# Two heads scored back to back, and x loaded in 256-column pieces, in an attention and Hadamard-FFN layer

## The chip, the cores and the metric

One Trainium2 chip, all 8 cores, one program. A core computes 2048 rows of the output: core c works on batch c // 2 and on four of its eight 512-row blocks (a low, two middle and a high one, so that the causal work is alike). The cores exchange nothing. The metric is the device time of the slowest core, in microseconds.

## The reference

```python
# x: (4, 4096, 2048) f32; 16 heads of 128
q = x @ W_Q + b_Q;  k = x @ W_K + b_K;  v = x @ W_V + b_V        # per head
p = softmax(causal(q k^T / sqrt(128)));  z = p v
x = layernorm(x + z W_O + b_O)
h = fwht(silu(x W1^T) * (x W3^T))        # hidden size 8192, Walsh-Hadamard transform
x = layernorm(x + h W2^T)
```

## The kernel before

`build()` emits five blocks, with hand-placed semaphores between the engines and a barrier after each block.

- "p0": x is cast to bf16 and transposed in DRAM into `xof` (own 2048 columns) and `xbf` (the batch's 4096 columns); half of the Hadamard transform is folded into W2.
- "att", the block that changes: 8 groups of two heads.
- "wo": output projection and first layernorm. "fa": W1 and W3 with silu. "fb": W2 and second layernorm.

A group of "att" has two stages. Its **projections** take x in column blocks: `load_xcols` (L346) queues on POOL 12 loads of 2 MB ([128 x 16 x 512] bf16) into two buffers `xcol0/1`: 4 of `xof` for Q, 8 of `xbf` for K and V. The Q loop takes the four blocks tq in pairs: 64 matmuls of 512 columns (L426), one bump of semaphore `s_pq` per pair, and DVE then moves 4 PSUM banks to `Q2` (L436). The K/V loop has for each of the 8 blocks kc 32 matmuls of 512 columns for K (L454) and 64 of 256 columns for V (L464), and one bump of `s_pk`. A load waits until the matmuls on its buffer are counted: in the K/V loop that is the block two earlier, so a load runs beside the block between.

Its **attention** goes head by head, and in a head through 4 slots s of 512 queries with nj = 8, 16, 24, 32 key tiles. For every four key tiles PE writes 4 banks of scores (L576), ACT takes all 4 banks in one exp of 128x2048 into `PT` (L585), and PE may write the banks again only after it: one batch, 40 in a group. DVE multiplies the last 8 key tiles by the causal mask (L595). Then p times v ("AV", L532): 4 x nj matmuls of 129 columns (the last column is the row sum). The AV matmuls of slot s-1 are dealt out between the score batches of slot s, 9 to 13 after each; those of the head's last slot come alone. PT is indexed by s % 2. DVE divides by the row sum (L547, L550) and SP issues a DMA transpose of each 128x128 result (L558); before it writes `z_sb` again, DVE waits for the transpose that read it.

On the same POOL and SP queues `conv_w13` (L380 to L395) converts W1 and W3 to bf16 for "fa": 16 pieces a group, loaded by POOL (L385) and stored by SP (L391) over two buffers. POOL reaches them only after the group's last x load is issued, and SP reaches the first transpose of the group only after the 16th store. Then POOL queues the next group's weights and its first two x blocks.

```python
                        elif i < 4:
                            wait_tok = (SEM("s_pq"), 2 * g + 1)
                        elif i < 6:
                            wait_tok = (SEM("s_pq"), 2 * g + 2)
                        else:
                            wait_tok = (SEM("s_pk"), 8 * g + (i - 6) + 1)
```

Of the kernel before, what the change touches and what calls it, by code (L numbers as in the profile page):

```python
# [9 lines left out]
BF16 = mybir.dt.bfloat16  # L10
# [4 lines left out]
S = 4096  # L15
# [92 lines left out]
def DR(lst):  # L108
    lst.append(lambda e: e.drain())


def build(dump=None, phases=("p0", "att", "wo", "fa", "fb")):
# [36 lines left out]
    with contextlib.ExitStack() as ctx:  # L149
# [137 lines left out]
        if "att" in phases:  # L287
            with contextlib.ExitStack() as actx:
# [4 lines left out]
                PT = [A(nc.sbuf_tensor("PT0", [128, 24 * 512], BF16)),  # L293
                      A(nc.sbuf_tensor("PT1", [128, 32 * 512], BF16))]
# [3 lines left out]
                xcol = [A(nc.sbuf_tensor(f"xcol{i}", [128, 8192], BF16)) for i in range(2)]  # L298
# [22 lines left out]
                xcol_v = [xcol[i].ap().rearrange("p (c t) -> p c t", c=16) for i in range(2)]  # L321

# [23 lines left out]
                def load_xcols(g):  # L346
                    toks = []
                    for i in range(12):
                        gi = g * 12 + i
                        bi = gi % 2  # L350
                        wait_tok = None
                        if i < 2:
                            if g >= 1:
                                wait_tok = (SEM("s_pk"), 8 * (g - 1) + (7 + i))
                        elif i < 4:
                            wait_tok = (SEM("s_pq"), 2 * g + 1)
                        elif i < 6:
# [3 lines left out]
                        if i < 4:  # L361
                            src = xof_v[:, :, i * 512:(i + 1) * 512]
                        else:
                            kc = i - 4
                            src = xbf_v[:, :, kc * 512:(kc + 1) * 512]
# [43 lines left out]
                for g in range(NG):  # L409
# [6 lines left out]
                    for tqp in range(2):  # L416
                        for tq in (2 * tqp, 2 * tqp + 1):
                            gi = g * 12 + tq
                            bi = gi % 2
                            W(q.pe, *x_toks[tq])  # L420
                            for h in range(2):
                                bank = (tq % 2) * 2 + h
                                if tokA[bank] is not None:
                                    W(q.pe, *tokA[bank])
                                for c in range(16):
                                    q.pe.append(lambda e, par=par, h=h, c=c, bi=bi, tq=tq, bank=bank: e.matmul(  # L426
                                        pb[bank][:], WQb[par][:, (h * 16 + c) * 128:(h * 16 + c + 1) * 128],
                                        xcol[bi][:, c * 512:(c + 1) * 512],
                                        start=(c == 0), stop=(c == 15)))
                        mv = DI(q.pe, SEM("s_pq"))  # L430
                        W(q.dve, SEM("s_pq"), mv)
                        for tq in (2 * tqp, 2 * tqp + 1):
                            for h in range(2):
                                hg = 2 * g + h
                                bank = (tq % 2) * 2 + h
                                q.dve.append(lambda e, h=h, tq=tq, hg=hg, bank=bank: e.tensor_scalar(  # L436
                                    out=Q2[:, h * T + tq * 512: h * T + (tq + 1) * 512],
                                    in0=pb[bank][:], scalar1=bqt_s[:, hg:hg + 1], scalar2=None,
                                    op0=ALU.add))
                        ev = DI(q.dve, SEM("s_pqf"))  # L440
                        for b in range(4):
                            tokA[b] = (SEM("s_pqf"), ev)

                    for kcp in range(4):
                        for kc in (2 * kcp, 2 * kcp + 1):
                            gi = g * 12 + 4 + kc
                            bi = gi % 2
                            W(q.pe, *x_toks[4 + kc])
                            for h in range(2):
# [597 lines left out]
```

How the kernel before makes its waits and increments, by code:

```python
def W(lst, sem, val):  # L97
    if val > 0:
        lst.append(lambda e, h=sem.h, v=val: e.wait_ge(h, v))
# [2 lines left out]
def DI(lst, sem):  # L102
    v = sem.bump()
    lst.append(lambda e, h=sem.h: e.drain().then_inc(h, 1))
    return v
# [62 lines left out]
        def DMA(lst, sem_name, fn, wait_tok=None):  # L168
            s = SEM(sem_name)
            if wait_tok is not None:
                W(lst, *wait_tok)
            v = s.dma()
            lst.append(lambda e, fn=fn, h=s.h: fn(e).then_inc(h, 16))
            return (s, v)
```

## Time and profile before

| | us |
|---|---|
| median of 2 runs (8480.08 and 8571.82) | 8525.95 |
| the profiled execution, its own time | 8486.26 |
| span of its slowest core, core 5 | 8484.7 |
| spans of the other cores | 8421.8 to 8460.3 |
| "att" block on core 5 (about 1117 to 4420) | 3303 |

Busy shares of the span: PE 65%, DVE 17%, ACT 12%, POOL 7%. PE is the engine to follow: in each stage one reads what ends its idle time. The timeline gives, for an engine, start, length, source line, output and inputs, count, and in brackets the idle time before and what ended it; consecutive equal instructions are one row. All five blocks follow one another, so a microsecond that the "att" block gains or loses is one of the whole.

### The profile page before, as it was taken

What the parts mean: (1) busy time and instruction counts of PE and PEld (TensorE: products, weight loads), DVE (VectorE), ACT (ScalarE), POOL (GpSimd) and SP (SyncE); (2) the same over time, 40 slices, a digit from 0 to 9 for tenths busy, and PEclk for the clock granted to TensorE, in tenths of its full rate; (3) what the DMA queues carried; (4) which work ended last, traced back from release to release, by engine and by line L of the source; (5) the groups of instructions that cost most, each with busy time, mean ns of one, the idle gap of its engine ahead of it and who ended that gap; (6) DMA issues with size and microseconds to landing.
All of it is one profiled execution on the core that took longest, in us unless ns stands there. A gap on an engine that the chain in (4) does not pass through costs nothing. (4 is left out here: it accounts for less than half of the span.)

```text
span 8484.7 us, 71755 instructions; the slowest of 8 cores (8421.8 to 8484.7 us)
## 1 busy us (share of the span) xinstructions
PE 5476.2 (65%) x27648; PEld 2638.1 (31%) x27648; DVE 1427.0 (17%) x2379; ACT 1010.7 (12%) x676; POOL 592.4 (7%) x776
## 2 busy tenths in 40 slices
PE   0023345657574747474737488888888888778787
PEld 0001123334342424242423133333333333333333
DVE  2034411221212121212123200000000000010101
ACT  0000002121213030303121011111111111000000
POOL 0001101000000000000000000000000000011011
PEclk9999997878797968787878799999999999889898
DMA  9975557272635454453624611111111111688887
GB/s 307 222 147 105 106 123 156 78 149 89 137 108 117 124 100 140 85 158 78 165 65 139 154 38 45 41 41 45 45 40 43 45 38 35 208 282 286 284 284 246
DMA packets 601221, 1081.68 MB, mean 127 GB/s; under 512 B 264128, under 2 KB 346048, under 8 KB 584384
## 3 DMA queue, kind: packets, MB, share of 16 engines
q0 software_dynamic: 236016, 538.01, 27.1%
q1 hardware_dynamic: 331024, 377.56, 16.1%
q10 hardware_dynamic: 33856, 161.51, 5.9%
q8 instruction: 236, 3.87, 0.2%
q14 instruction: 89, 0.73, 0.0%
HBM read 934.38 MB, written 234.88 MB: 138 GB/s over the span
## 5 line engine op out<-in xcount | busy, mean ns | idle before, releaser
L790 PE MATMUL psum<-Y_fm,W1b 128*128 128x512 bf16 x4096 | 1111.9, 433 | 297.2 <-DVEq L104 172.2
L915 PE MATMUL psum<-W2pb,HHc 128*128 128x512 bf16 x4096 | 922.3, 384 | 270.5 <-DMA W2pb<-w2p 228.6
L585 ACT ACTIVATE PT<-psum,expb,scl 128x2048 bf16<-128x2048 f32 x320 | 658.3, 2057 | 2374.2 <-PEq L104 2374.2
L795 PE MATMUL psum<-Y_fm,W3b 128*128 128x512 bf16 x4096 | 925.8, 379 | 0.0
L532 PE MATMUL psum<-V2e,PT 128*128 128x129 bf16 x5120 | 436.5, 253 | 574.9 <-DVEq L104 555.5
L266 PE MATMUL psum<-w2i,h64b 64*64 64x512 bf16 x512 | 241.0, 624 | 870.4 <-DVEq L104 851.4
L790 PEld LDWEIGHTS psum<-Y_fm,W1b 128*128 128x128 bf16 x4096 | 436.3, 109 | 952.6 <-issue 610.7
L576 PE MATMUL psum<-Q,K 128*128 128x512 bf16 x1280 | 431.3, 471 | 433.9 <-ACTq L104 401.1
L915 PEld LDWEIGHTS psum<-W2pb,HHc 128*128 128x128 bf16 x4096 | 395.6, 99 | 797.2 <-issue 353.8
L532 PEld LDWEIGHTS psum<-V2e,PT 128*128 128x128 bf16 x5120 | 376.7, 114 | 759.5 <-issue 759.5
L795 PEld LDWEIGHTS psum<-Y_fm,W3b 128*128 128x128 bf16 x4096 | 400.6, 98 | 483.5
L806 DVE TENSOR_TENSOR h_sb<-psum,tmp_f 128x1024 bf16<-128x1024 f32 x128 | 156.8, 1225 | 2311.8 <-ACTq L104 2311.8
L454 PE MATMUL psum<-xcol,WKb 128*128 128x512 bf16 x2048 | 470.1, 389 | 110.2 <-DMA xcol<-xbf 91.2
L464 PE MATMUL psum<-WVb,xcol 128*128 128x256 bf16 x4096 | 457.6, 273 | 0.0
L464 PEld LDWEIGHTS psum<-WVb,xcol 128*128 128x128 bf16 x4096 | 400.7, 98 | 60.1
L273 DVE CAST w2o<-psum 64x512 bf16<-64x512 f32 x512 | 317.1, 676 | 549.4 <-PEq L104 316.6
L266 PEld LDWEIGHTS psum<-w2i,h64b 64*64 64x64 bf16 x512 | 67.2, 154 | 1043.2 <-issue 1043.2
L801 ACT ACTIVATE tmp_f<-psum 128x1024 f32<-128x1024 f32 x128 | 131.1, 1024 | 2022.8 <-PEq L104 2022.8
L426 PE MATMUL psum<-xcol,WQb 128*128 128x512 bf16 x1024 | 242.7, 401 | 146.9 <-DMA xcol<-xof 141.5
L595 DVE SCALAR_TENSOR_TENSOR PT<-qmp_s,PT 128x512 bf16<-128x512 f32 x512 | 315.4, 686 | 75.7 <-ACTq L104 66.3
L674 PE MATMUL psum<-WOb,z_fm 128*128 128x512 bf16 x1024 | 240.0, 398 | 135.8 <-DMA WOb<-wo 92.4
L576 PEld LDWEIGHTS psum<-Q,K 128*128 128x128 bf16 x1280 | 139.0, 110 | 596.9 <-issue 560.7
(63 smaller groups left out, 1958.3 us busy)
## 6 DMA issues: line engine op xcount, KB each, us to landing
xcol<-xbf POOLq DMA_DIRECT2D x64, 2048.0 KB, 10.5
W2pb<-w2p POOLq DMA_DIRECT2D x256, 512.0 KB, 7.4
W2pb<-w2p SPq DMA_DIRECT2D x256, 512.0 KB, 5.3
xcol<-xof POOLq DMA_DIRECT2D x32, 2048.0 KB, 25.2
w2i<-w2t POOLq DMA_DIRECT2D x128, 256.0 KB, 4.1
xf_sb<-x_batch SPq DMA_DIRECT2D x16, 2048.0 KB, 36.7
w2p<-w2o ACTq DMA_DIRECT2D x128, 256.0 KB, 3.1
w13s<-w1t POOLq DMA_DIRECT2D x64, 512.0 KB, 7.9
```

What stands on the lines that cost most here:

```text
L266: q.pe.append(lambda e, fpar=fpar, c=c: e.matmul(pb[4 + c][0:64, :], h64b[:], w2i[fpar][:, c * 512:(c + 1) * 512], start=True, stop=True))
L273: q.dve.append(lambda e, fpar=fpar, c=c: e.tensor_copy(w2o[fpar][:, c * 512:(c + 1) * 512], pb[4 + c][0:64, :]))
L426: q.pe.append(lambda e, par=par, h=h, c=c, bi=bi, tq=tq, bank=bank: e.matmul(pb[bank][:], WQb[par][:, (h * 16 + c) * 128:(h * 16 + c + 1) ...
L454: q.pe.append(lambda e, par=par, h=h, c=c, bi=bi, bank=bank: e.matmul(pb[bank][:], WKb[par][:, (h * 16 + c) * 128:(h * 16 + c + 1) * 128], ...
L464: q.pe.append(lambda e, c=c, bi=bi, kt=kt, par=par, zbank=zbank: e.matmul(pb[zbank][:, 0:256], xcol[bi][:, c * 512 + kt * 128: c * 512 + ( ...
L532: q.pe.append(lambda e, j=j, q4=q4, h=h, zb=4 + q4, ji=ji, nj=nj, sp2=s_ % 2: e.matmul(pb[zb][:, 0:129], PT[sp2][:, j * 512 + q4 * 128: j ...
L576: q.pe.append(lambda e, h=h, j=j, s=s, bank=bank: e.matmul(pb[bank][:], K2[:, h * S + j * 128:h * S + (j + 1) * 128], Q2[:, h * T + s * 51 ...
L585: q.act.append(lambda e, jj0=jj0, sp2=s % 2: e.activation(out=PT[sp2][:, jj0 * 512:(jj0 + 4) * 512], in_=pba[:, 0:2048], func=AF.Exp, bias ...
L595: q.dve.append(lambda e, j=j, s=s, sp2=s % 2: e.scalar_tensor_tensor(out=PT[sp2][:, j * 512:(j + 1) * 512], in0=qmp_s[:, s * 512:(s + 1) * ...
L790: q.pe.append(lambda e, wpar=wpar, c=c, tq=tq: e.matmul(pb[tq % 2][:], W1b[wpar][:, c * 128:(c + 1) * 128], Y_fm[:, c * T + tq * 512:c * T ...
L795: q.pe.append(lambda e, wpar=wpar, c=c, tq=tq: e.matmul(pb[2 + tq % 2][:], W3b[wpar][:, c * 128:(c + 1) * 128], Y_fm[:, c * T + tq * 512:c ...
L915: q.pe.append(lambda e, i=i, ts2=ts2, dc=dc, bank=bank, par=par, wb=wb: e.matmul(pb[bank][:], HHc[par][:, i * 256 + ts2 * 128:i * 256 + (t ...
```

## The change

x comes in pieces of 256 columns: 24 loads of 1 MB a group, into buffers of half the size, and every 512-column block is computed as two halves. `s_pq` is now bumped once per block (4 a group instead of 2), `s_pk` once per block as before. A load i waits for the bump of the block to which load i - 2 belongs. Q and K matmuls have 256 columns, twice as many of them, writing the two halves of a bank; V matmuls stay as they are, 32 to a half. The room goes to PT: both buffers hold 32 key tiles, one for each head.

In the attention both heads go through a slot together: scores of head 0, scores of head 1, then AV of head 0 and AV of head 1, with nothing dealt out between score batches. The sizes, counts and operands of these instructions are as before.

```diff
-                PT = [A(nc.sbuf_tensor("PT0", [128, 24 * 512], BF16)),
-                      A(nc.sbuf_tensor("PT1", [128, 32 * 512], BF16))]
+                PT = [A(nc.sbuf_tensor(f"PT{i}", [128, 32 * 512], BF16)) for i in range(2)]
...
-                xcol = [A(nc.sbuf_tensor(f"xcol{i}", [128, 8192], BF16)) for i in range(2)]
+                xcol = [A(nc.sbuf_tensor(f"xcol{i}", [128, 4096], BF16)) for i in range(2)]
...
                 def load_xcols(g):
-                    for i in range(12):
-                        gi = g * 12 + i
+                    for i in range(24):
+                        gi = g * 24 + i
                         bi = gi % 2
                         wait_tok = None
-                        if i < 2:
+                        prev = i - 2
+                        if prev < 0:
                             if g >= 1:
-                                wait_tok = (SEM("s_pk"), 8 * (g - 1) + (7 + i))
-                        elif i < 4:
-                            wait_tok = (SEM("s_pq"), 2 * g + 1)
-                        elif i < 6:
-                            wait_tok = (SEM("s_pq"), 2 * g + 2)
+                                wait_tok = (SEM("s_pk"), 8 * (g - 1) + 7 + (prev + 2))
+                        elif prev < 8:
+                            wait_tok = (SEM("s_pq"), 4 * g + prev // 2 + 1)
                         else:
-                            wait_tok = (SEM("s_pk"), 8 * g + (i - 6) + 1)
+                            kc = (prev - 8) // 2
+                            wait_tok = (SEM("s_pk"), 8 * g + kc + 1)
...
+                            for half in range(2):
+                                li = 8 + 2 * kc + half
+                                bi = (g * 24 + li) % 2
+                                W(q.pe, *x_toks[li])
+                                for h in range(2):
...
+                                    for c in range(16):
+                                        q.pe.append(lambda e, par=par, h=h, c=c, bi=bi, half=half, bank=bank: e.matmul(
+                                            pb[bank][:, half * 256:(half + 1) * 256],
+                                            WKb[par][:, (h * 16 + c) * 128:(h * 16 + c + 1) * 128],
+                                            xcol[bi][:, c * 256:(c + 1) * 256],
+                                            start=(half == 0 and c == 0), stop=(half == 1 and c == 15)))
+                                for kt in (2 * half, 2 * half + 1):
...
-                                    av_units = emit_av_units(av_units, per_batch)
...
+                    for s in range(NSLOT):
+                        emit_scores2(0, s)
+                        emit_scores2(1, s)
+                        emit_av2(0)
+                        emit_av2(1)
```

How the rows stand on POOL's queue, for the x loads of one group and the first conversion load (before):

```order
L367 DMA xcol<-xof 128x16x512 [waits s_pk] x2
L367 DMA xcol<-xof 128x16x512 [waits s_pq] x2
L367 DMA xcol<-xbf 128x16x512 [waits s_pq] x2
L367 DMA xcol<-xbf 128x16x512 [waits s_pk] x6
L385 DMA w13s<-w3t 128x2x1024 [waits s_wcw0]
```

and with the change:

```order
L368 DMA xcol<-xof 128x16x256 [waits s_pk] x2
L368 DMA xcol<-xof 128x16x256 [waits s_pq] x6
L368 DMA xcol<-xbf 128x16x256 [waits s_pq] x2
L368 DMA xcol<-xbf 128x16x256 [waits s_pk] x14
L386 DMA w13s<-w3t 128x2x1024 [waits s_wcw0]
```

The six s_pk loads of whole blocks became fourteen of half blocks, two to each value of the semaphore; the conversions still stand behind the last of them.

PE's rows at the start of a group's attention, before (scores are psum<-Q,K, AV is psum<-V2e,PT):

```order
L576 MATMUL psum<-Q,K 128x512 x12
L532 MATMUL psum<-V2e,PT 128x129 x9
L576 MATMUL psum<-Q,K 128x512 x4
L532 MATMUL psum<-V2e,PT 128x129 x9
L576 MATMUL psum<-Q,K 128x512 x4
L532 MATMUL psum<-V2e,PT 128x129 x9
L576 MATMUL psum<-Q,K 128x512 x4
L532 MATMUL psum<-V2e,PT 128x129 x5
```

and the whole of a group's attention with the change:

```order
L527 MATMUL psum<-Q,K 128x512 x16
L562 MATMUL psum<-V2e,PT 128x129 x64
L527 MATMUL psum<-Q,K 128x512 x32
L562 MATMUL psum<-V2e,PT 128x129 x128
L527 MATMUL psum<-Q,K 128x512 x48
L562 MATMUL psum<-V2e,PT 128x129 x192
L527 MATMUL psum<-Q,K 128x512 x64
L562 MATMUL psum<-V2e,PT 128x129 x256
```

Scores and AV stand apart now: 16 score matmuls are four batches, two for each head.

DVE's rows where the first two results of a group are divided (L547 and L550, after the change L574 and L577) and masks (L595, after L545) follow; before:

```order
L547 RECIPROCAL rz_sb<-psum 128x1
L550 TENSOR_SCALAR z_sb<-psum,rz_sb 128x128
L595 SCALAR_TENSOR_TENSOR PT<-qmp_s,PT 128x512 [waits s_exp] x8
L547 RECIPROCAL rz_sb<-psum 128x1 [waits s_av,s_ztr0]
L550 TENSOR_SCALAR z_sb<-psum,rz_sb 128x128
L547 RECIPROCAL rz_sb<-psum 128x1 [waits s_ztr1]
```

and with the change:

```order
L574 RECIPROCAL rz_sb<-psum 128x1
L577 TENSOR_SCALAR z_sb<-psum,rz_sb 128x128
L574 RECIPROCAL rz_sb<-psum 128x1 [waits s_av,s_ztr0]
L577 TENSOR_SCALAR z_sb<-psum,rz_sb 128x128
L574 RECIPROCAL rz_sb<-psum 128x1 [waits s_ztr1]
L577 TENSOR_SCALAR z_sb<-psum,rz_sb 128x128
L574 RECIPROCAL rz_sb<-psum 128x1 [waits s_ztr2]
L577 TENSOR_SCALAR z_sb<-psum,rz_sb 128x128
L574 RECIPROCAL rz_sb<-psum 128x1 [waits s_ztr3]
L577 TENSOR_SCALAR z_sb<-psum,rz_sb 128x128
L545 SCALAR_TENSOR_TENSOR PT<-qmp_s,PT 128x512 [waits s_exp] x16
```

The first wait for a transpose (s_ztr0) now stands ahead of the masks of the second slot, where before the masks of the second slot stood ahead of it.

## Rows read from the trace of the kernel before

**Rows 1.** Windows by stage, core 5: projections, then attention, of a group
```profile
core 5: us, PE busy (x) PEld busy (x) DVE busy (x) ACT busy (x) POOL busy (x), PEclk, DMA share, GB/s
...
1583.00:1755.00 172.00, 144.51 (x896) 87.96 (x896) 30.01 (x63) 0.00 (x0) 15.80 (x16) 0.94 0.49 152
1755.00:1989.00 234.00, 111.78 (x800) 66.72 (x800) 54.24 (x122) 82.29 (x40) 14.55 (x16) 0.69 0.50 92
...
2161.00:2392.00 231.00, 106.44 (x800) 63.46 (x800) 54.14 (x121) 82.29 (x40) 15.27 (x17) 0.72 0.49 94
```

**Rows 2.** Timeline of PE, projections of the second group: start, length, instruction, idle
```profile
1583.37 13.97 PE L426 MATMUL psum<-xcol,WQb 128*128 128x512 bf16 x64 [0.76 <-issue]
1608.01 15.86 PE L426 MATMUL psum<-xcol,WQb 128*128 128x512 bf16 x64 [10.67 <-DMA xcol<-xof]
1634.58 9.31 PE L454 MATMUL psum<-xcol,WKb 128*128 128x512 bf16 x32 [10.71 <-DMA xcol<-xbf]
1643.73 7.15 PE L464 MATMUL psum<-WVb,xcol 128*128 128x256 bf16 x64
1651.22 7.07 PE L454 MATMUL psum<-xcol,WKb 128*128 128x512 bf16 x32 [0.34 <-issue]
```

**Rows 3.** Timeline of POOL's queue, the same group
```profile
1598.11 2.30 POOL L367 DMA_DIRECT2D xcol<-xof  x2 [179.52 <-PEq L104]
...
1709.01 1.16 POOL L367 DMA_DIRECT2D xcol<-xbf  x1 [13.24 <-PEq L104]
1723.41 1.15 POOL L367 DMA_DIRECT2D xcol<-xbf  x1 [13.24 <-PEq L104]
1724.55 1.45 POOL L385 DMA_DIRECT2D w13s<-w1t  x2
```

**Rows 4.** Landing of xcol loads, of W1b loads; then queue 0, 1680 to 1690 us
```profile
DMA to landing us min/median/max: 9.3/11.6/45.3
...
DMA to landing us min/median/max: 5.8/6.0/19.0
...
q0 software_dynamic: 528, 2.10, 62.2%
```

**Rows 5.** Timeline of PE, attention of the second group
```profile
1755.13 1.82 PE L576 MATMUL psum<-Q,K 128*128 128x512 bf16 x4 [3.47 <-DVEq L104]
1759.35 1.87 PE L576 MATMUL psum<-Q,K 128*128 128x512 bf16 x4 [2.40 <-ACTq L104]
...
1843.61 1.57 PE L532 MATMUL psum<-V2e,PT 128*128 128x129 bf16 x13 [35.58 <-DVEq L104]
...
1876.49 9.81 PE L532 MATMUL psum<-V2e,PT 128*128 128x129 bf16 x128 [8.54 <-DVEq L104]
1886.95 1.02 PE L576 MATMUL psum<-Q,K 128*128 128x512 bf16 x4 [0.66 <-issue]
1890.37 1.02 PE L576 MATMUL psum<-Q,K 128*128 128x512 bf16 x4 [2.40 <-ACTq L104]
1893.90 1.87 PE L576 MATMUL psum<-Q,K 128*128 128x512 bf16 x4 [2.50 <-ACTq L104]
```

**Rows 6.** Timeline of DVE, the same attention
```profile
1834.02 0.17 DVE L547 RECIPROCAL rz_sb<-psum 128x1 f32<-128x1 f32 x1 [47.41 <-DMA zTst<-z_sb]
...
1838.43 4.91 DVE L595 SCALAR_TENSOR_TENSOR PT<-qmp_s,PT 128x512 bf16<-128x512 f32 x8 [0.19 <-issue]
```

**Rows 7.** Timeline of SP's queue, the same group
```profile
1736.04 89.42 SPq L391 DMA_DIRECT2D w1b<-w13s  x16
1825.62 66.39 SPq L558 DMA_TRANSPOSE zTst<-z_sb  x16
```

**Rows 8.** Windows of two score stretches (columns as in rows 1)
```profile
1755.00:1767.00 12.00, 6.20 (x19) 2.19 (x20) 4.99 (x8) 5.08 (x3) 1.43 (x2) 0.51 0.86 187
1893.00:1903.00 10.00, 6.59 (x28) 3.15 (x29) 2.50 (x4) 4.74 (x3) 0.00 (x0) 0.50 0.14 54
```

**Rows 9.** Page, groups: busy, mean ns, idle before and its releaser
```profile
L532 PE MATMUL psum<-V2e,PT 128*128 128x129 bf16 x5120 | 436.5, 253 | 574.9 <-DVEq L104 555.5
```

More of the change, by code:

```diff
@@ L321, in build, with xc @@
                 xcol_v = [xcol[i].ap().rearrange("p (c t) -> p c t", c=16) for i in range(2)]
+                def xc(load_i):
+                    return load_i % 2
                 projdone = [None]
@@ L414, in build @@
                         W(q.pe, *t)
[L416 to L420, printed above, removed]
+                    for tq in range(4):
+                        for half in range(2):
+                            li = 2 * tq + half
+                            bi = (g * 24 + li) % 2
+                            W(q.pe, *x_toks[li])
@@ L421, in build @@
                             for h in range(2):
                                 bank = (tq % 2) * 2 + h
-                                if tokA[bank] is not None:
+                                if half == 0 and tokA[bank] is not None:
                                     W(q.pe, *tokA[bank])
                                 for c in range(16):
[L426 to L429, printed above, removed]
+                                    q.pe.append(lambda e, par=par, h=h, c=c, bi=bi, tq=tq, half=half, bank=bank: e.matmul(
+                                        pb[bank][:, half * 256:(half + 1) * 256],
+                                        WQb[par][:, (h * 16 + c) * 128:(h * 16 + c + 1) * 128],
+                                        xcol[bi][:, c * 256:(c + 1) * 256],
+                                        start=(half == 0 and c == 0), stop=(half == 1 and c == 15)))
@@ L430, in build @@
                         mv = DI(q.pe, SEM("s_pq"))
                         W(q.dve, SEM("s_pq"), mv)
[L432 to L439, printed above, removed]
+                        for h in range(2):
+                            hg = 2 * g + h
+                            bank = (tq % 2) * 2 + h
+                            q.dve.append(lambda e, h=h, tq=tq, hg=hg, bank=bank: e.tensor_scalar(
+                                out=Q2[:, h * T + tq * 512: h * T + (tq + 1) * 512],
+                                in0=pb[bank][:], scalar1=bqt_s[:, hg:hg + 1], scalar2=None,
+                                op0=ALU.add))
@@ L440, in build @@
                         ev = DI(q.dve, SEM("s_pqf"))
[L441 to L442 removed]
+                        tokA[(tq % 2) * 2] = (SEM("s_pqf"), ev)
+                        tokA[(tq % 2) * 2 + 1] = (SEM("s_pqf"), ev)
                     for kcp in range(4):
                         for kc in (2 * kcp, 2 * kcp + 1):
[L446 to L449, printed above, removed]
[L450 to L468 removed]
@@ L603, in build @@
-                        prev = None
-                        av_units = []
-                        for s in range(NSLOT):
-                            st, av_units = emit_scores(s, av_units)
-                            av_units = emit_av_units(av_units, 1 << 30)
-                            av_units = av_unit_list(st)
-                            prev = st
-                        emit_av_units(av_units, 1 << 30)
+                    av_guard = [SEM("s_av").n, SEM("s_av").n]
+                    slot_st = [None, None]
@@ L612, in build @@
+                    for s in range(NSLOT):
[3 more added lines that the diff above has]
+                        emit_av2(1)
+                    for h in range(2):
+                        hg = 2 * g + h
                         for tk in ztr_tok:
```

208 lines of the change are left out of this document (95 added, 113 removed).

## The prediction

> **What bounds the kernel now.** I read the stage windows first, since every microsecond of the "att" block counts in full. They show a projection stage of 172 us in a group and an attention stage of 231 to 234 us [rows 1]. In the first PE is busy for 145 of 172 us; in the second it is busy for 112 and ACT for 82 of 234, so attention is a matter of waits.
>
> PE's timeline of the projections shows which waits there are. Twice in a group PE stands for 10.7 us until an x block lands: before the second pair of Q blocks and before the first K/V block [rows 2]. From then on a K/V block takes 14.4 us (the distance of the loads on POOL, 1709.01 to 1723.41 [rows 3]) and the next block's load, 9.3 us when alone [rows 4], is hidden beside it: the gap is 0.34 us. Each stop has a second price, the clock: the 64 Q matmuls behind it took 15.86 us against 13.97 without a stop, and the 32 K matmuls 9.31 against 7.07 [rows 2]. I take 2.05 us for a restart.
>
> PE's timeline of the attention shows a score batch (four matmuls, then the exp) every 3.42 us at the full clock of 2.4 GHz (1886.95 to 1890.37) and every 4.2 us at 1.2 GHz (1755.13 to 1759.35) [rows 5]; the granted clock of that stretch is 0.51 [rows 8]. One stop of 35.6 us stands out, ended by DVE [rows 5]. DVE's timeline says what held it: 47.4 us for a transpose of z_sb, behind which the masks (4.91 us) had to wait [rows 6]. SP's timeline says why: its first transpose was issued at 1825.62, when the 16 conversion stores begun at 1736.04 were through [rows 7]. So the queue order of SP, not DVE's work, makes that stop.
>
> **Part 1: x in halves, projections.** The two loads of a block wait for the semaphore of the block before, and that is bumped only when both of its halves are computed. Both buffers are in use until then. So no load runs beside matmuls of another block: PE finishes a block, POOL issues two loads of 1 MB, and PE stands until the first has landed; only the second is hidden. This holds for blocks tq 1 to 3 and kc 0 to 7, 11 stops in a group where there were 2; only tq 0 is prefetched.
>
> How long is a stop? For 2 MB it is 10.7 us. A load of 1 MB in rows of 512 bytes is not in the trace. Its neighbours are xcol (2 MB, rows of 1 KB, 9.3 us at least) and W1b (0.5 MB, rows of 256 bytes, 5.8 us) [rows 4]. 3.5 us for 1.5 MB makes 2.3 for the 1 MB less, so I take 10.7 - 2.3 = 8.4 us. The ends are 10.7 - 3.5 = 7.2 us (as quick as W1b) and 10.7 us (as slow as now).
>
> After: 88 x (8.4 + 2.05) = 920 us. Before: 16 x (10.7 + 2.05) = 204 us. **Net +716 us.** With the ends of the load it is +610 and +918. The second half should not stop PE: it is issued 1.15 us later (2.30 for two issues [rows 3]) and 32 matmuls after a restart take some 6 us.
>
> The Trainium skill weighs differently here: "DMA: Bandwidth & Descriptors", section Specifications, puts the smallest transfer for line rate at 512 bytes, so the new rows would lose nothing. In the trace, 2.10 MB filled the engines for 62.2% of 10 us, 6.2 us [rows 4]; by that rule half of it goes, a stop is 10.7 - 3.1 = 7.6 us, and the sum would be 70 us less. My 8.4 gives the shorter rows part of the blame.
>
> Matmuls of 256 columns in place of 512: 7.15 / 64 = 111.7 ns each, against 13.97 / 64 = 218.3 [rows 2]. Two for one cost 5.1 ns more; 128 Q and 256 K matmuls in each of 8 groups make 3072, **+16 us**. Bank evacuation on DVE (30 us of 172 [rows 1]) lies beside the stops. More than this the split can't cost PE, since V matmuls stay as they are; it can't gain, since the columns are the same.
>
> **Part 2: the order in attention.** I walk through one group, from its first score matmul.
>
> The conversions first. They used to start 30.6 us ahead of it (1724.55 to 1755.13 [rows 3, 5]): two blocks of 14.4, less the 0.8 + 1.15 us of issue, and 3.7 us of hand-over. Now they start behind the last pair of x loads, 0.8 + 2.3 us into the stop before kc 7, which ends 8.4 + 2.05 + 14.4 = 24.9 us later; 24.9 - 3.1 + 3.7 = 25.5 us ahead. The last store came 100.9 us after the first conversion load (1825.46), so now at 75.4 us.
>
> PE reaches the AV of slot 1 well before: four batches, 64 AV, eight batches, some 57 us. But head 1's division of slot 0 waits on DVE for transposes of head 0, those stand behind the stores on SP, and the masks of slot 1 stand behind that division. Before, AV resumed 18.1 us after the last store (1843.61 [rows 5]). The same chain gives 75.4 + 18.1 = 93.5 us. The long stop stays; only what is done ahead of it changes.
>
> From there to the end:
> - AV: 128 of them took 9.81 us [rows 5]; less a restart of 2.05, that is 61 ns each. 128, 192 and 256 cost 7.8, 11.7 and 15.6 us, plus in each of three slots 2.05 for a restart and 0.85 until DVE has freed the first bank for head 1: 43.8 us.
> - Scores: slot 2 has 12 batches, slot 3 has 16. After a dense stretch two batches run at 3.42 us, and the third has matmuls of 1.87 us, those of the lower clock [rows 5]. With nothing between the exps I expect the rest to stay there, at 4.25 a batch (4.22 by the starts, 1.87 + 2.40 by work and wait [rows 5]): 2 x 3.42 + 10 x 4.25 = 49.3 and 2 x 3.42 + 14 x 4.25 = 66.4 us. AV starts beside the last exp of each slot: 2 x 2.4 = 4.8 less.
>
> 93.5 + 43.8 + 115.7 - 4.8 = 248 us, against 232.5 (the mean of 234 and 231 [rows 1]): +15.5 in a group, **+124 us**. The waits for masks do go: 8.54 us before the head's last AV, for one [rows 5]. They are paid back by AV work that was hidden beside exps and isn't now. Bounds: -85 if everything keeps the full clock (the first rival), +350 if all AV runs at the lower one (13 in 1.57 us [rows 5], 121 ns each, for 576).
>
> A rule of the skill speaks against this part: "Perfetto Trace Analysis", Optimization Strategy, says that regimes with different bounds gain by being interleaved. By it alone the loss is what was hidden, 384 AV a group at 61 ns, 187 us in all instead of 124; the difference is the mask waits, which it doesn't count.
>
> **The sum.** 8486.3 (the profiled execution's own time) + 716 + 16 + 124 = **8486 + 856 = 9342 us**. The median of the two runs shown, 8525.95, is 0.5% above this base; one run is at 8480, the other at 8572, so I stay with the profiled one. The other four blocks are untouched. All cores have the same program, so I expect the same spread.
>
> **Rivals.**
> - *The score stretches keep the full clock.* Then 24 batches a group cost 0.83 us less and three AV restarts fall away: 24 x 0.83 + 6.15 = 26 us, 209 in all: 9133 us. For it: the first two batches after AV do run so. Against it: the third doesn't, and at the start of the attention PE stays at 0.51 through its score batches [rows 5, 8].
> - *Short rows make the smaller load no quicker.* Stops stay at 10.7 us: 88 x 2.3 = 202 more, 9544 us. For it: four times the bytes of W1b took only 1.6 times as long, so bytes are not all that counts. Against it: the engines are filled while 2 MB move [rows 4].
> - *Not slower: the loads are hidden after all.* Place: PE's wait at the head of each block. If loads ran beside the second half, as 7 us of landing beside 7.15 us of matmuls almost allows, the 11 stops fall to nothing: 8486 + 16 + 124 - 204 = 8422 us. It decides from where stop and restart together come under 2.7 us (88 x 2.7 - 64 = 170, 2%). Against it: the order rows show the loads waiting for s_pq and s_pk, and the code bumps those once per block.
> - *AV no longer waits for DVE*, worth at most the 555.5 us of that row [rows 9]: 9342 - 555 = 8787 would need the long stop to go, which hangs on SP. I count it with the remainder.
>
> **How the numbers follow.** Forecast 0.66 (its own range 9240 to 9440), full clock 0.14, slow load 0.12, hidden loads 0.02, the remainder 0.06, spread on both sides. The range 9120 to 9570 takes in the first three and the bounds of the load. A measurement of this kernel can tell about 2% from no change; slower by more than that has 0.96, within it 0.03, faster 0.01.
>
> **What would show it.** In the changed profile: 11 stops "<-DMA xcol" in a group, near 8.4 us each, about 90 in all; projection stages of some 262 us; scores at 4.2 us a batch with a granted clock near 0.5; a stop of some 35 us before slot 1's AV, ended by DVE; attention stages near 248 us. I am wrong if x loads run beside matmuls of another block, if the scores run at 3.42 us throughout, or if "att" grows by under 500 us.

## The result, and the profile after

| | us |
|---|---|
| before, median of 10 runs (8480.08 to 9067.26) | 8688.4 |
| after, median of 12 runs (9294.23 to 9859.0) | 9461.9 |
| after / before, undisturbed runs, 95% interval | 1.0964 (1.0905 to 1.1023) |
| predicted, 9342 / 8486.3 | 1.101 |
| profiled execution of after, its own time | 9768.34 |

The kernel became 9.6% slower. The ratio times the 8486.3 us of the prediction's base is 9304 us, 38 us under the forecast.

One thing is needed to read the numbers: in many executions, the profiled one of after (9768 us) among them, a die or all cores are granted a lower clock for part of the time, so each stage is read on a core that ran its matmuls at full speed there (named each time), and ratios come from undisturbed executions only. Core 2 ran the first groups of "att" so: 32 matmuls of 256 columns in 3.66 us. In "fa" (last row below) its clock is 0.81, and matmuls of 512 columns take 421 ns where before had 379.

Windows of after, core 2, columns as in [rows 1]: projections, then attention, of the third group; a score stretch; a piece of "fa".

```profile
2169.50:2432.40 262.90, 163.04 (x1280) 134.85 (x1279) 29.78 (x62) 0.00 (x0) 28.12 (x26) 0.82 0.40 106
2432.40:2677.90 245.50, 111.81 (x795) 60.95 (x799) 54.79 (x122) 82.30 (x40) 16.00 (x18) 0.61 0.44 81
...
2535.00:2575.00 40.00, 16.79 (x36) 4.56 (x36) 7.07 (x16) 20.04 (x10) 0.00 (x0) 0.51 0.02 4
...
7200.00:7600.00 400.00, 344.92 (x1266) 137.77 (x1291) 24.49 (x20) 42.77 (x40) 22.95 (x20) 0.81 0.16 40
```

The projection stage went from 172 us [rows 1] to 263 (262 predicted), the attention stage from 231 to 234 to 245.5 (248 predicted), and its clock from about 0.7 to 0.61. The 40 us with nothing but scores stand at 0.51, as the two short stretches of [rows 8] did.

PE's timeline of the projections, core 2, answers to [rows 2]:

```profile
2203.80 9.37 PE L427 MATMUL psum<-xcol,WQb 128*128 128x256 bf16 x64 [8.08 <-DMA xcol<-xof]
...
2289.09 5.90 PE L456 MATMUL psum<-xcol,WKb 128*128 128x256 bf16 x32 [8.19 <-DMA xcol<-xbf]
2294.82 3.66 PE L467 MATMUL psum<-WVb,xcol 128*128 128x256 bf16 x32
...
2313.91 5.44 PE L456 MATMUL psum<-xcol,WKb 128*128 128x256 bf16 x32 [8.44 <-DMA xcol<-xbf]
```

A block is now: a stop of 8.1 to 9.6 us in this group, a slow first run of 32, three runs at 3.66 us with no wait. The second half never stops PE. POOL's queue [rows 3] and the landing of all xcol loads [rows 4], core 2:

```profile
2378.32 2.29 POOL L368 DMA_DIRECT2D xcol<-xbf  x2 [21.64 <-PEq L104]
2402.44 2.30 POOL L368 DMA_DIRECT2D xcol<-xbf  x2 [21.83 <-PEq L104]
2404.73 1.44 POOL L386 DMA_DIRECT2D w13s<-w1t  x2
```

```profile
DMA to landing us min/median/max: 7.1/9.7/34.2
```

POOL issues the loads in pairs, 24 us apart, and has waited for PE in front of each pair. A load lands in 7.1 us at least, where 2 MB took 9.3. The groups of the page give the sum of these stops, and what answers to [rows 9] (columns as there, core 2):

```profile
L779 PE MATMUL psum<-Y_fm,W3b 128*128 128x512 bf16 x4012 | 1058.9, 421 | 6.7
...
L456 PE MATMUL psum<-xcol,WKb 128*128 128x256 bf16 x4096 | 600.6, 318 | 550.7 <-DMA xcol<-xbf 550.7
...
L562 PE MATMUL psum<-V2e,PT 128*128 128x129 bf16 x5120 | 356.4, 238 | 337.9 <-DVEq L104 327.0
...
L427 PE MATMUL psum<-xcol,WQb 128*128 128x256 bf16 x2048 | 295.5, 319 | 254.9 <-DMA xcol<-xof 249.3
```

The scores in the page of before and in that of after:

```profile
L576 PE MATMUL psum<-Q,K 128*128 128x512 bf16 x1280 | 431.3, 471 | 433.9 <-ACTq L104 401.1
```

```profile
L527 PE MATMUL psum<-Q,K 128*128 128x512 bf16 x1240 | 552.1, 593 | 740.7 <-ACTq L104 695.0
```

The row of L779 is the 421 ns of "fa". 550.7 us are 64 stops, 249.3 are 24 and the first load of all. AV's waits for DVE fell from 555.5 to 327.0 us, but the waits of the scores for ACT grew from 401.1 to 695.0, and the attention stages are longer. PE's timeline of the attention shows both; it answers to [rows 5] (one record of the first batch is missing):

```profile
2432.40 0.81 PE L527 MATMUL psum<-Q,K 128*128 128x512 bf16 x3 [3.68 <-DVEq L104]
...
2475.03 1.86 PE L527 MATMUL psum<-Q,K 128*128 128x512 bf16 x4 [2.40 <-ACTq L104]
...
2522.74 5.24 PE L562 MATMUL psum<-V2e,PT 128*128 128x129 bf16 x64 [37.32 <-DVEq L104]
2529.33 3.84 PE L562 MATMUL psum<-V2e,PT 128*128 128x129 bf16 x64 [1.34 <-DVEq L104]
...
2669.55 7.52 PE L562 MATMUL psum<-V2e,PT 128*128 128x129 bf16 x128 [0.97 <-DVEq L104]
```

Batches stand 4.27 us apart at 1.2 GHz (1.87 of work, 2.40 of waiting for the exp). The long stop is there, 37.3 us, and ends 90.3 us after the stage began. The other AV waits, 8.5 us in [rows 5], are now about 1 us, while 36 of the 40 batches of a group wait 2.4 us for ACT (288 waits in the block). Behind the long stop stand the same two queues as in [rows 6, 7], here DVE and SP of core 2:

```profile
2513.51 0.17 DVE L574 RECIPROCAL rz_sb<-psum 128x1 f32<-128x1 f32 x1 [59.34 <-DMA zTst<-z_sb]
...
2517.52 4.90 DVE L545 SCALAR_TENSOR_TENSOR PT<-qmp_s,PT 128x512 bf16<-128x512 f32 x8 [0.19 <-issue]
```

```profile
2418.22 88.13 SPq L392 DMA_DIRECT2D w1b<-w13s  x16
2506.54 36.93 SPq L585 DMA_TRANSPOSE zTst<-z_sb  x16
```

SP holds back the first transpose until its 16 conversion stores are through, at 2506.35, 74.0 us into the attention (75.4 predicted). DVE has stood for 59.3 us by then, and the masks stand behind it.

### The profile page after: what moved, and what is told of

It reads as the page before. It is cut to its first block and busy times, and to the rows that moved or that the text cites. A ratio compares the mean times of both kernels' runs of the same rounds, so it can differ in the third digit from the quotient of the medians.

```text
span 9766.7 us, 77901 instructions; the slowest of 8 cores (9525.8 to 9766.7 us)
## 1 busy us (share of the span) xinstructions
PE 6141.7 (63%) x30408; PEld 3118.7 (32%) x30720; DVE 1430.6 (15%) x2379; ACT 1010.7 (10%) x676; POOL 703.8 (7%) x872
## 3 DMA queue, kind: packets, MB, share of 16 engines
q8 instruction: 260, 4.26, 0.2%
## 5 line engine op out<-in xcount | busy, mean ns | idle before, releaser
L774 PE MATMUL psum<-Y_fm,W1b 128*128 128x512 bf16 x4016 | 1187.5, 459 | 295.5 <-DVEq L104 172.7
L899 PE MATMUL psum<-W2pb,HHc 128*128 128x512 bf16 x4014 | 1097.6, 439 | 269.7 <-DMA W2pb<-w2p 220.3
L779 PE MATMUL psum<-Y_fm,W3b 128*128 128x512 bf16 x4012 | 1058.9, 421 | 6.7
L527 PE MATMUL psum<-Q,K 128*128 128x512 bf16 x1240 | 552.1, 593 | 740.7 <-ACTq L104 695.0
L456 PE MATMUL psum<-xcol,WKb 128*128 128x256 bf16 x4096 | 600.6, 318 | 550.7 <-DMA xcol<-xbf 550.7
L266 PE MATMUL psum<-w2i,h64b 64*64 64x512 bf16 x512 | 240.9, 623 | 872.9 <-DVEq L104 853.9
L899 PEld LDWEIGHTS psum<-W2pb,HHc 128*128 128x128 bf16 x4096 | 436.6, 109 | 931.0 <-issue 924.0
L456 PEld LDWEIGHTS psum<-xcol,WKb 128*128 128x128 bf16 x4096 | 460.4, 114 | 680.4 <-issue 567.5
L779 PEld LDWEIGHTS psum<-Y_fm,W3b 128*128 128x128 bf16 x4096 | 433.4, 106 | 590.0 <-issue 458.3
L562 PE MATMUL psum<-V2e,PT 128*128 128x129 bf16 x5120 | 356.4, 238 | 337.9 <-DVEq L104 327.0
L790 DVE TENSOR_TENSOR h_sb<-psum,tmp_f 128x1024 bf16<-128x1024 f32 x128 | 156.7, 1224 | 2541.7 <-ACTq L104 2541.7
L562 PEld LDWEIGHTS psum<-V2e,PT 128*128 128x128 bf16 x5120 | 343.1, 107 | 374.0 <-issue 373.9
L427 PE MATMUL psum<-xcol,WQb 128*128 128x256 bf16 x2048 | 295.5, 319 | 254.9 <-DMA xcol<-xof 249.3
L545 DVE SCALAR_TENSOR_TENSOR PT<-qmp_s,PT 128x512 bf16<-128x512 f32 x512 | 318.1, 685 | 818.7 <-ACTq L104 815.7
```

The costliest lines, as they stand in the source:

```text
L266: q.pe.append(lambda e, fpar=fpar, c=c: e.matmul(pb[4 + c][0:64, :], h64b[:], w2i[fpar][:, c * 512:(c + 1) * 512], start=True, stop=True))
L427: q.pe.append(lambda e, par=par, h=h, c=c, bi=bi, tq=tq, half=half, bank=bank: e.matmul(pb[bank][:, half * 256:(half + 1) * 256], WQb[par] ...
L456: q.pe.append(lambda e, par=par, h=h, c=c, bi=bi, half=half, bank=bank: e.matmul(pb[bank][:, half * 256:(half + 1) * 256], WKb[par][:, (h ...
L527: q.pe.append(lambda e, h=h, j=j, s=s, bank=bank: e.matmul(pb[bank][:], K2[:, h * S + j * 128:h * S + (j + 1) * 128], Q2[:, h * T + s * 51 ...
L545: q.dve.append(lambda e, j=j, s=s, h=h: e.scalar_tensor_tensor(out=PT[h][:, j * 512:(j + 1) * 512], in0=qmp_s[:, s * 512:(s + 1) * 512], s ...
L562: q.pe.append(lambda e, j=j, q4=q4, h=h, zb=zb, nj=nj: e.matmul(pb[zb][:, 0:129], PT[h][:, j * 512 + q4 * 128: j * 512 + (q4 + 1) * 128], ...
```

## The experiments

In all experiments the 304 DMA transposes (of x, z_sb and y) are plain copies of the same tiles, so x, the z tiles and y are not transposed; the first run measures what that costs. Stage sums are read from PE's timeline, over all 8 groups, on the core named; "at full clock" means that the matmul runs of its projections are those of [rows 2] or their halves. Times are the lowest of a kernel's executions beside the lowest of before in the same session. Where whole executions of two kernels are compared, the "die time" is used: the median span of the four cores of one die, the shortest that any execution of the kernel shows.

**1. The base.** The kernel before, with the plain copies.

```diff
-                                                          lambda e, q4=q4, col=col, h=h: e.dma_start_transpose(
+                                                          lambda e, q4=q4, col=col, h=h: e.dma_start(
                                                               out=zTst[h][:, col:col + 128], in_=z_sb[q4][:]))
```

> The kernel before with plain DMA copies of the same tiles in place of its 304 DMA transposes (x in the first block, the 256 results z_sb, y ahead of the FFN): the transpositions are left out, so the output isn't the reference's; queues, waits and all else stay. It is the base for the other kernels of this study, which leave out the same. If a copy of z_sb takes about as long as its transpose (2.3 us to landing), the attention block looks as before: projection stages of 172 us, attention stages of 230 to 234, one stop of some 35 us in each; ratio 0.97 to 1.02, with differences in the first block and ahead of the FFN only.

Measured: 8395.7 us, before beside it 8441.94. Core 4: projections 1386 us, attention 1819 (173.2 and 227.4 a group); before has 1388 and 1842 on core 5. The copies change the time by half a per cent, so the stages can be compared with this base. Its die time is 8338.7 us.

**2. The whole change on that base.**

> The changed kernel with the same copies in place of the transpositions. My account: 856 us over the base, ratio 1.10 to it; 11 stops for x in a group at 8.4 us, projection stages of 262 to 270 us, attention stages of 244 to 248. The rivals (full clock in the score stretches, or a load no quicker than 2 MB) would show attention stages of 222 us, or stops of 10.7 us.

Measured: 9409.09 us. Core 5, at full clock: projections 2044 us, attention 1938. Against the base +658 and +119, and the block from 3212 to 3988 us, **+776**. The die time is 9138.0 us, +799 over the base; 9138.0 / 8338.7 = 1.096, as between before and after. PE's timeline, core 5:

```profile
2188.87 5.19 PE L458 MATMUL psum<-xcol,WKb 128*128 128x256 bf16 x32 [8.46 <-DMA xcol<-xbf]
2193.90 3.66 PE L469 MATMUL psum<-WVb,xcol 128*128 128x256 bf16 x32
...
2449.12 1.02 PE L529 MATMUL psum<-Q,K 128*128 128x512 bf16 x4 [0.34 <-issue]
2452.54 1.02 PE L529 MATMUL psum<-Q,K 128*128 128x512 bf16 x4 [2.40 <-ACTq L104]
2455.96 1.87 PE L529 MATMUL psum<-Q,K 128*128 128x512 bf16 x4 [2.40 <-ACTq L104]
```

The 88 stops sum to 736.5 us, 8.37 each. The restart in the first row costs 5.19 - 3.66 = 1.5 us. Over the block the first matmuls behind a stop take 5.31 us on average in the K/V loop (64 runs of 32, 3.66 at full clock) and 8.79 in the Q loop (24 runs of 64, 7.15 at full clock): 1.65 us a restart in both loops, not 2.05. After the dense stretch shown two batches keep the full clock and the third does not, as the prediction took it; in some slots only one does (slot 2 in the group of after above, where the second batch takes 1.86 us).

**3. The order alone.** x in blocks of 512 as before, both heads through a slot together. The room for the larger PT comes from one buffer instead of two for each weight.

```diff
+                PT = [A(nc.sbuf_tensor(f"PT{i}", [128, 32 * 512], BF16)) for i in range(2)]
+                WQb = [A(nc.sbuf_tensor("WQb0", [128, 4096], BF16))] * 2
...
+                    for s in range(NSLOT):
+                        emit_scores2(0, s)
+                        emit_scores2(1, s)
+                        emit_av2(0)
+                        emit_av2(1)
```

> Base plus the new order of the attention alone (both heads in a slot, scores, then AV), x still in 2 MB loads and blocks of 512 columns. The weight buffers are single instead of double to make room for the larger PT; a group's weights are loaded only after the projections of the group before in any case. Transpositions left out as in the base. My account: attention stages some 5 us shorter than 248, since the conversions start as early as in the base, so +10 us a group, 60 to 130 us in all, ratio to the base 1.007 to 1.015; projections unchanged at 172 us. Rival (the order pays for itself with the mask waits it removes): 0.99 or less. Rival (all AV that was hidden is lost): +187 us, 1.022.

Measured: 8484.76 us. Core 4, at full clock: projections 1382 (unchanged), attention 1899, **+80**. Windows of one group's attention, of the base (core 4) and of this run (core 4):

```profile
2076.80:2304.00 227.20, 105.86 (x788) 64.63 (x800) 54.49 (x122) 82.28 (x40) 14.53 (x16) 0.71 0.48 94
```

```profile
2087.40:2328.20 240.80, 114.50 (x795) 62.74 (x800) 54.84 (x123) 82.28 (x40) 15.11 (x17) 0.60 0.46 88
```

The same matmuls take 8.6 us more, and the clock is 0.60 and not 0.71. Over the block: waits for ACT from 406.1 to 695.0 us (+289), AV's waits for DVE from 526.1 to 259.1 (-267), PE busy in the attention from 851.8 to 918.4 (+67). Together +89, against +80 by the stages; the base's trace lacks 56 more records of score matmuls than this one, so its busy time looks somewhat too short. The order trades one wait for another almost evenly, and most of the loss is matmuls at the lower clock. The die time is 8456.5 us, 118 over the base. Such times repeat to some 40 us (the six lowest of the base's dies lie between 8338.7 and 8374.3), so they confirm that the loss is of this size, and not the 80 itself.

**4. The halves alone.** The order of before, x in 256-column pieces with one bump a block.

```diff
+                xcol = [A(nc.sbuf_tensor(f"xcol{i}", [128, 4096], BF16)) for i in range(2)]
...
+                        elif prev < 8:
+                            wait_tok = (SEM("s_pq"), 4 * g + prev // 2 + 1)
```

> Base plus x in halves alone, the attention in its old order with the old PT; transpositions left out as in the base. My account: +716 +16 us and some 5 us a group for the later conversions, +730 to +800 us, ratio to the base 1.086 to 1.095; projection stages of 262 to 270 us, attention stages of 234 to 240. If the new order were the larger part of the whole, this would be under 1.05. The two parts alone should add up to the whole within 1%.

Measured: 9535.24 us. In the profile core 4's projections grow from 253 us in the second group to 286 in the last, so its stages are read from the first two groups, which ran at full clock: projections 257.2 and 253.4 us, as in run 2 (258.0 and 255.5), attention 234.0 and 240.9 against 227.4 and 229.8. The projection loss is the halves' alone. The die time is 9050.1 us, 711 over the base (1.085), a little under the 730 to 800 expected. With the 118 of run 3 that is 829, where the whole change has 799: the parts add up to the whole within 30 us, 0.3% of the time. That the halves lengthen the attention too (18 us in these two groups, 31 over the block) has the sign of the 39 between runs 2 and 3, and fits their later conversions: POOL's first conversion load stands 24.6 us ahead of the attention in run 2 and 30.8 in run 3. No run moves the conversions alone, so this cause is argued and not shown.

**5. One bump for each half.** The same pieces, but the semaphore counts halves and a load waits only for the half that used its buffer.

```diff
-                        elif prev < 8:
-                            wait_tok = (SEM("s_pq"), 4 * g + prev // 2 + 1)
+                        elif i < 10:
+                            wait_tok = (SEM("s_pq"), 8 * g + i - 1)
                         else:
-                            kc = (prev - 8) // 2
-                            wait_tok = (SEM("s_pk"), 8 * g + kc + 1)
+                            wait_tok = (SEM("s_pk"), 16 * g + i - 9)
...
-                        mv = DI(q.pe, SEM("s_pq"))
+                            mv = DI(q.pe, SEM("s_pq"))
```

> The changed kernel (transpositions left out as in the base), but s_pq and s_pk are bumped after each half, so that a load waits for the half that used its buffer and not for the whole block. Nothing else differs. My account (the cost is the stop, not the 256 columns): the matmuls of a half take 7.15 us in the K/V blocks, 3.6 in Q, a load 0.8 + 7.0; so gaps of about 1 us at a K/V half and 4 at a Q half in place of 8.4 at a block, few restarts: projection stages of 175 to 200 us, 500 to 700 us less than the changed kernel. Rival (short rows or the DMA itself are the limit): projection stages stay above 245 us.

Measured: 9140.79 us. PE's timeline, core 4:

```profile
2034.73 5.67 PE L427 MATMUL psum<-xcol,WQb 128*128 128x256 bf16 x32 [3.55 <-DMA xcol<-xof]
...
2068.00 4.36 PE L456 MATMUL psum<-xcol,WKb 128*128 128x256 bf16 x32 [0.78 <-DMA xcol<-xbf]
...
2076.80 4.36 PE L456 MATMUL psum<-xcol,WKb 128*128 128x256 bf16 x32 [0.23 <-issue]
```

The gaps are about as long as expected: in the Q loop 26 of 4.2 us on average, some three a group; up to 1.3 us between K/V halves, and 3.2 to 5.7 us before the first of a group. They are 202.3 us in all (the 42.4 of the first load among them) where run 2 had 779.8. The projection stage is 204.4 us, 51 less than run 2's but above what was expected, and the rows say by what: a run of 32 took 4.36 us and not 3.66, for want of clock. The K/V loop has 32 such runs in a group, 0.7 x 32 = 22 us; without them the stage would be some 182 us, an estimate. Longer matmuls also hide more of a load, but the die time settles that: 8613.1 us in another execution, at a clock of 0.85, is 525 less than run 2's, within the 500 to 700 expected. The stops come from where the semaphore is bumped, and hardly from the size of the pieces.

**6. Keeping the clock up.** In slots 2 and 3 of after, four further matmuls (of the same operands, into a bank that AV writes again later) behind each batch but the first and the last of a slot, while ACT works. They compute nothing that is used.

```diff
+                                if s >= 2 and 3 < j < nj - 1:
...
+                                    for dm in range(4):
+                                        q.pe.append(lambda e, h=h, s=s, j=j: e.matmul(
+                                            pb[7][:], K2[:, h * S + j * 128:h * S + (j + 1) * 128],
```

> The changed kernel (transpositions left out as in the base) with 4 matmuls more, of 512 columns into bank 7, behind each score batch of slots 2 and 3 but the first and the last of a head: 22 batches a group; bank 7 is rewritten by AV, and nobody reads these results. My account (the lower clock costs 0.85 us in a batch): PE then stays at the full clock, batches go from 4.27 to 3.42 us, attention stages are some 20 to 24 us shorter, 150 to 200 us in all. Rival (the batch rate has nothing to do with the clock): 0 us or, if the added matmuls come in the way, up to 0.9 us more a batch.

Measured: 9072.68 us, 1.0635 of before (1.0451 to 1.082). Core 5, at full clock: attention 1829 against run 2's 1938, **-109**, 13.6 us a group and not 20 to 24. PE's timeline, and two windows of it:

```profile
2481.59 1.02 PE L529 MATMUL psum<-Q,K 128*128 128x512 bf16 x4 [1.15 <-ACTq L104]
2482.70 1.03 PE L546 MATMUL psum<-Q,K 128*128 128x512 bf16 x4
2485.01 1.03 PE L529 MATMUL psum<-Q,K 128*128 128x512 bf16 x4 [1.28 <-ACTq L104]
...
2502.23 1.86 PE L529 MATMUL psum<-Q,K 128*128 128x512 bf16 x4 [2.50 <-ACTq L104]
2506.49 1.86 PE L529 MATMUL psum<-Q,K 128*128 128x512 bf16 x4 [2.40 <-ACTq L104]
2508.58 1.86 PE L546 MATMUL psum<-Q,K 128*128 128x512 bf16 x4 [0.23 <-issue]
```

```profile
2470.00:2500.00 30.00, 18.80 (x133) 9.16 (x130) 4.07 (x14) 14.50 (x8) 0.00 (x0) 1.00 0.04 9
2500.00:2540.00 40.00, 26.61 (x222) 14.74 (x223) 10.67 (x22) 18.41 (x9) 0.00 (x0) 0.87 0.01 3
```

With filled gaps the clock stays at 1.00 and a batch takes 3.42 us; between the last batch of one head and the second of the next nothing fills them, the clock falls and two batches are slow before it is back. The expectation counted 22 filled batches a group, the edit fills 20 (640 added matmuls on record): at 0.85 us each that is 136 us in the block. The added matmuls themselves waited for DVE to empty their bank, 7 times, 31.2 us in all; 109 + 31 = 140. So the 4.27 us a batch are the clock, and the clock is PE's pauses.

**7. The conversion stores moved off SP.** On after: POOL issues the stores, each behind the next load.

```diff
-                    W(q.sp, *lt)
-                    w13_st[par] = DMA(q.sp, f"s_wcw{par}",
+                    w13_st[par] = DMA(q.pool, f"s_wcw{par}",
...
+                    lt = conv_load(16 * g)
+                    for k in range(16 * g, 16 * g + 16):
+                        nlt = conv_load(k + 1) if k + 1 < 16 * g + 16 else None
+                        conv_store(k, lt)
+                        lt = nlt
```

> The changed kernel (transpositions left out as in the base) with the 16 conversion stores of a group issued by POOL instead of SP, each behind the load of the next piece. My account (the long stop is SP's queue): the copies of z_sb are issued at once, the stop of 35 to 38 us ahead of slot 1's AV goes, attention stages of 205 to 215 us, 240 to 290 us less in all; projections unchanged. Rival (DVE's own masks or a slow landing make the stop): at least 25 us of it stay in a group.

Measured: 8902.17 us. Core 5, at full clock: attention 1676 against run 2's 1938, **-262**; the die time is 8880.7 us, 257 less. SP's queue and PE's timeline of one group, core 5:

```profile
2284.98 194.12 SPq L598 DMA_DIRECT2D zTst<-z_sb  x32
```

```profile
2317.90 1.86 PE L540 MATMUL psum<-Q,K 128*128 128x512 bf16 x4 [2.40 <-ACTq L104]
2320.21 5.71 PE L575 MATMUL psum<-V2e,PT 128*128 128x129 bf16 x64 [0.44 <-issue]
2327.24 3.84 PE L575 MATMUL psum<-V2e,PT 128*128 128x129 bf16 x64 [1.32 <-DVEq L104]
```

SP now issues the first z tile 19.7 us into the attention (which began at 2265.25) instead of 70, and slot 1's AV starts 0.44 us behind the last batch. AV's waits for DVE are 41.3 us in the whole block. The long stop was the order on SP's queue, as the prediction had it.

**8. Both repairs on the kernel before.** Stores on POOL, and the Q loop's semaphore bumped and its banks emptied for every block instead of every pair; order and block size as before.

```diff
-                        elif i < 4:
-                            wait_tok = (SEM("s_pq"), 2 * g + 1)
                         elif i < 6:
-                            wait_tok = (SEM("s_pq"), 2 * g + 2)
+                            wait_tok = (SEM("s_pq"), 4 * g + i - 1)
```

> The kernel before (transpositions left out as in the base) with two repairs and nothing of the change: s_pq is bumped for each Q block instead of each pair, so that Q loads run beside matmuls as K/V loads do, and the conversion stores go to POOL as in the run beside it. My account: three gaps of some 3 us in a group in place of two of 10.7 with restarts, 13 to 17 us; the long stop gone, 25 to 33 us: 300 to 380 us less than the base, ratio 0.955 to 0.965 to it. Rival (the stop turns up elsewhere, since POOL now holds the next x loads longer): under 200 us less.

Measured: 8069.16 us, before beside it 8532.88. Core 5, at full clock: projections 1254 (-132), attention 1608 (-211), **-343** together. PE's timeline, core 5:

```profile
1824.52 8.75 PE L436 MATMUL psum<-xcol,WQb 128*128 128x512 bf16 x32 [3.50 <-DMA xcol<-xof]
1833.61 7.07 PE L436 MATMUL psum<-xcol,WQb 128*128 128x512 bf16 x32 [0.34 <-issue]
1845.16 8.75 PE L463 MATMUL psum<-xcol,WKb 128*128 128x512 bf16 x32 [4.48 <-DMA xcol<-xbf]
```

The two stops of 10.7 us [rows 2] are 3.5 and 4.5 now. The same kernel was run again beside the next one:

> The two repairs once more (kernel before, transpositions left out as in the base, s_pq per Q block, conversion stores on POOL), for a ratio with more rounds: 0.95 to 0.97 to the kernel before, attention stages of 200 us and projection stages of 157.

Measured: 8157.3 us, on core 4 158.2 and 201.2 us a group, where the first run had 156.7 and 201.0.

**9. AV dealt out later.** On run 8: AV is dealt out only from the third batch of a slot on, 16 at a time instead of 9 to 13, when its masks are long done, and the AV of head 0's last slot comes behind head 1's first two batches.

```diff
+                            per_batch = -(-nav // max(1, nj // 4 - 2))
...
+                                    if j > 7:
+                                        av_units = emit_av_units(av_units, per_batch)
...
-                        emit_av_units(av_units, 1 << 30)
```

> The two repairs and a third: the AV matmuls of a slot are dealt out from the third score batch of the next slot on instead of the first, 16 after each, and head 0's last AV (128 matmuls) stands behind head 1's first two batches instead of alone; transpositions left out as in the base. This takes the good half of the change (no wait for masks) without its bad half (scores and AV apart). My account: of 40 us a group that PE waits for DVE, 28 to 38 go; attention stages of 163 to 175 us, 200 to 300 us less than the two repairs alone, ratio 0.96 to 0.975 to them, about 0.93 to the kernel before. Rival (three score batches in a row let the clock fall and eat it up, 0.85 us a batch): attention stages stay above 185 us.

Measured: **7841.02 us, 0.9236 of before (0.9204 to 0.9268)**, of which about half a per cent belongs to the plain copies (8395.7 against 8441.94 in run 1). It is faster than both kernels of this document; like all runs here it leaves out the transpositions. Core 4, at full clock: attention 1372 us, 171.5 a group. PE's timeline, core 4:

```profile
1988.63 1.02 PE L590 MATMUL psum<-Q,K 128*128 128x512 bf16 x4 [1.20 <-ACTq L104]
1989.74 1.08 PE L545 MATMUL psum<-V2e,PT 128*128 128x129 bf16 x16
1992.05 1.02 PE L590 MATMUL psum<-Q,K 128*128 128x512 bf16 x4 [1.24 <-ACTq L104]
...
2005.84 1.02 PE L590 MATMUL psum<-Q,K 128*128 128x512 bf16 x4 [2.40 <-ACTq L104]
2007.31 8.84 PE L545 MATMUL psum<-V2e,PT 128*128 128x129 bf16 x128 [0.44 <-issue]
```

AV lies in the pauses of the scores, and there the batches stand 3.42 us apart, those of the full clock (the first ones of a slot, without AV between them, still stand mostly at 4.26); the last slot of head 0 starts 0.44 us behind head 1's scores, with no wait for a mask. AV waits for DVE 12 times in the block, 39.5 us, where run 8 had 321.3.

## Why the prediction was right

The stages carry it. On cores at full clock, with the numbers of runs 1 and 2:

| term | predicted | measured |
|---|---|---|
| stops: 88 x 8.4 - 16 x 10.7 | +568 | +560 |
| their restarts: 72 x 2.05 | +148 | +111 |
| matmuls of 256 columns | +16 | about +8 |
| gaps between K/V blocks that go | not in the sum | -19 |
| the wait for the first load of all, which scatters | not in the sum | -8 |
| projections in all | +732 | +658 |
| attention | +124 | +119 |
| block | +856 | +776 |

*The stops.* There are 88, at the head of every block but the first, 8.37 us each. The interpolation between 2 MB in rows of 1 KB and 0.5 MB in rows of 256 bytes held: a load of 1 MB lands in 7.1 us at least. The rival of short rows (10.7 us) falls, and so does the one of hidden loads: run 5 shows that the loads do get hidden when the bump comes per half, and POOL's rows of after show that they don't here. The stop is 8.4 where the estimate by the rule of the Trainium skill, "DMA: Bandwidth & Descriptors", Specifications (512 bytes are enough for line rate), gave 7.6. No run loads 1 MB in longer rows, so this shows the size of the load's time and not which share of it the rows have.

*The restarts are the term that was mis-sized.* 2.05 us was the mean of two rows of before, after 10.7 us of idle time; after 8.4 us it is 1.65 (run 2). 88 of them cost 145 us, and the 16 of before 34: +111 and not +148. Three smaller terms point the same way, the last of them by chance. From start to start, 32 matmuls of 256 columns take 3.49 us in run 2 and 32 of 512 take 6.90 in before, so two for one cost 2.5 ns and not 5.1: the prediction divided whole runs, whose last matmul ends later than the next would start, and counted that tail twice. The gap of 0.34 us between K/V blocks, 55 of them and 18.9 us in before, goes where a stop comes in (run 1 shows them as 0.56, but each run of 32 lacks one record there). And the first load of all stops PE for 43.3 us instead of 51.7, which is scatter and not the smaller load: run 3 has 43.4 with one of 2 MB. 560 + 111 + 8 - 19 - 8 = 652, beside 658 by the stages; 6 us stay unassigned. The prediction had 732 on the projections, 74 too many.

*The attention.* +124 was right in size, and both stages that it compared were 2 to 6 us too long, which cancels in the difference (248 and 232.5 predicted, the latter from two groups; means over the groups are 244.7 and 230.3 in the two profiles, 242.3 and 227.4 in runs 2 and 1). Run 3 gives the order +80 of it; the other 39 go with the halves, most likely through the later conversions, for which the walk had 5 us a group. The walk's stations were met: last conversion store at 74.0 us (75.4), AV again at 90.3 (93.5), DVE to free a bank 0.97 (0.85), batches at 4.27 (4.25). The first rival, full clock in the score stretches, falls by the window at 0.51, and run 6 shows what it would have been worth. The fourth, no more waits for DVE, falls by the 37 us stop. The rule of "Perfetto Trace Analysis", Optimization Strategy, in the Trainium skill (interleaving regimes with different bounds may help) has the sign of run 3, and of run 9 the other way round. The 187 us that counting the hidden AV alone gave are twice the 80 of the order: it leaves out the 267 us of AV's waits for DVE that the new order saved in run 3, and the clock.

The mechanism was right in both parts, and the sizes were too large by the terms above. Where the prediction's 9342 us stand against 9304 (the ratio on the same base), the 80 us that the block had too many are partly made up elsewhere; by how much cannot be told, since the interval of the ratio is 100 us wide.

## What to carry to other kernels

Splitting a load into halves hides it only if the semaphore that frees its buffer is bumped per half as well: with the same pieces, the waits for x were 779.8 us with one bump a block and 202.3 with one for each half. A DMA that waits for nothing can still be 50 us late behind others on its queue, and the engine that the profile names (DVE here) is then innocent; ask what stands ahead of it in the queue of the engine that issues it. Work that is dealt out into another engine's pauses pays twice, by its own time and by PE's clock, provided that its inputs are ready: 9 to 13 AV right behind the first scores waited for masks, 16 from the third batch on did not.

## What the runs showed that was not expected

- Matmuls that were added only to keep the clock up waited for another engine themselves: 31.2 us of run 6 went to DVE emptying the bank that they write, and the gain was 109 us instead of 140.
- The price of a restart scatters, from 1.3 to 2.7 us after some 8.4 us of idle time (run 2, 88 of them), and its mean is the same in both loops. One or two rows, as the prediction and the rows above show, do not give it.
- POOL issuing both ends of the conversion costs it nothing that shows: 262 us came out of the attention of run 7, and its projections stayed at 2040 us against 2044.
